# The RNN's state product as six bf16 products of parts, in a four-layer recurrent stage on one core

## The chip, the cores and the metric

The kernel runs on one core of a Trainium2 chip. The metric is the device time of one execution in microseconds (us); lower is better. A core has five engines with instruction queues of their own: TensorE (PE; its weight loads are listed apart as PEld), VectorE (DVE), ScalarE (ACT), GpSimd (POOL) and SyncE (SP), which only issues transfers here. They wait for one another through semaphores.

## What is computed

The whole program is eight layers on x of 8 sequences x 256 time steps x 128 features. The change lies in the third pair: an LSTM, a delta-rule memory whose result is added to x, and a plain RNN on that sum, each recurrent in time:

```python
def _L2_cond2_ref(x, h0, Wx, Wh, b):
    xW = jnp.einsum('ntd,dh->nth', x, Wx) + b
    def step(prev_h, xw_t):
        next_h = jnp.tanh(prev_h @ Wh + xw_t)
        return (next_h, next_h)
    _, hs = jax.lax.scan(step, h0, jnp.swapaxes(xW, 0, 1))
    return jnp.swapaxes(hs, 0, 1)
...
x = x + _L2_attn_ref(_L2_cond_ref(x, cond, ...LSTM...), ...delta rule...)
x = x + _L2_ffn_ref(_L2_cond2_ref(x, cond, Wx, Wh, b), ...)
```

Here the state is 128 features x 8 sequences, all in float32.

## The kernel before

The layers run as stages, one after the other. `recurrent_stages` (tag l2r in the trace) runs four of them at once in waves of 16 time steps (TC = 16): in *body* k the LSTM works on wave k, the projections of its output on wave k-1, the delta rule on wave k-2, the output of the delta rule (its squares, the cell, the product with w_out) on wave k-3, the RNN on wave k-4 (`waves`). There are 16 waves, so the LSTM runs in bodies 0 to 15, the delta rule in 2 to 17, the output in 3 to 18 and the RNN in 4 to 19. Every body is a loop over 16 steps, and the order of each engine's instructions is written out by hand; a step on one engine goes through the layers in a fixed order, and each instruction waits for the semaphores of what it needs.

TensorE's order in a step: `retrieve` (L427, the delta rule reads its state), in step 0 `rnn_inputs` for the first column of the new wave (L398, which needs `add_out`), `rnn_product` (L404), `spread_delta` (L439, waits until VectorE has masked the rows), `lstm_products` (L388, 24 small bf16 products, wait for the split of h), then pieces of inputs, projections and output that have no hurry, and `values` (L413) of the next step.

VectorE's order: in step 0 `add_out` (L859), `masked` (L788, the rows from d_ps), `lstm_h` and `split_h` (L760 to L782, the LSTM's state and its three bf16 parts), `summed` (L796, two halves, pre = outer product + beta times state), `project`, `output` (among them the reduce L839 in steps 0, 1, 2, 3, 4, 6, 7, 9, the cell L848 in step 10, the transpose L854 in step 11), `lstm_cell` (L750, L753).

ScalarE: pieces of `project` and `output`, `rnn_tanh` (L555), `new_state` (L548, two halves), `lstm_gates`, `lstm_tanh`. GpSimd: `kept` (L641, beta times state, two halves, starts when the new state's half is there), pieces of `project`, in step 4 `save` (L722).

The LSTM already multiplies in parts. Its weights are split once at the start, on GpSimd (L725 to L731): high part, rest, middle part, low part, each bf16; its state is split on VectorE in every step. `high(ap)` views the upper 16 bits of a float32 tile as bf16. While GpSimd has nothing else to do (bodies 0 and 1) `split_alone` (L766, L768) takes both inputs from SBUF; later `split_h` goes through PSUM. The RNN's product is one float32 matmul of r_wh with the state of the step before in `r_ring`; it waits only for `r_ready`, which `rnn_tanh` raises.

At the start of the stage GpSimd clears three buffers behind the weight split (L732 to L734), and the last of these raises `consts_ready`, for which TensorE's `lstm_bias` (L358) waits.

Of the kernel before, what the change touches and what calls it, by code (L numbers as in the profile page):

```python
# [258 lines left out]
def recurrent_stages(nc, tag, x, y, wx, wh, bias, w_in, w_tok, w_q, beta_bias, w_out, sel_v, mask_r, mask_k, mask_q, mask_l, gate_sel,  # L259
# [8 lines left out]
    with ExitStack() as stack:  # L268
# [27 lines left out]
        selv_bf = mem.sb("selv_bf", [P, P], BF16)  # L296

        r_ring = mem.sb("r_ring", [P, SLOTS, B])

        lstm_ps = [mem.ps(f"lstm_ps{n}", [P, CHUNK]) for n in "ab"]  # L300
        d_ps, m_ps = (mem.ps(n, [P, CHUNK]) for n in ("d_ps", "m_ps"))
# [7 lines left out]
                 "kn_ready", "kn_stored", "kn_loaded", "v_stored", "beta_done", "beta_stored", "top_ready", "v_rested", "mid_ready",  # L309
                 "v_split", "v_loaded", "knt_psum", "knt_ready", "kn_spread", "q_spread", "outer_ready", "d_psum", "row_ready",  # L310
                 "o_psum", "bs_ready", "sq_ready", "sig_ready", "sq_sq_ready", "cell_done", "cell_turned",
                 "out_psum", "x_added", "r_psum", "r_ready", "y_saved")
        s = {n: mem.sem(n) for n in names}
        pre_ready, state_ready = ([mem.sem(f"{n}_{h}") for h in "ab"] for n in ("pre_ready", "state_ready"))
        beta_loaded = [mem.sem(f"beta_loaded{q}") for q in range(BETA_SLOTS)]
# [12 lines left out]
        def rnn_at(n, count=1):  # L328
            half, slot = (1, n % TC - 1) if 1 <= n % TC <= TCH else (0, (n - TCH - 1) % TC)
            at = (4 * TCH + slot) * B  # L330
            return lstm_ps[half][:, at:at + count * B]
# [18 lines left out]
        with nc.Block() as block:  # L350

            @block.tensor
            def _(pe):
# [46 lines left out]
                                     start=lo > 0 and not has_bias(w + 4, int(lo == 1)), stop=False, skip_group_check=True)  # L400

                def rnn_product(n):
                    pe.wait_ge(s["r_ready"], n + 1)
                    nc.tensor.matmul(rnn_at(n), r_wh, r_ring[:, (n - 1) % SLOTS, :], start=False, stop=True,  # L404
                                     skip_group_check=True).then_inc(s["r_psum"], 1)

                def values(n):
                    if n % TC == 0:
# [88 lines left out]
                for g in range(4):  # L497
                    lstm_inputs(0, 0, g)
                pe.wait_ge(s["w_split"], 4)
                for k in range(BODIES + 1):  # L500
                    lstm, proj, delta, out, rnn = waves(k)
                    for step in range(TC):
                        final = k == NTC + 2 and step == 0
                        n = (k - 2) * TC + step
                        if n == 0:
                            values(0)
                        if delta is not None or final:
                            retrieve(n)
                        if rnn is not None:
                            if step == 0:  # L510
                                rnn_inputs(rnn, 0, 1)
                            rnn_product(rnn * TC + step)
                        if delta is not None:
                            spread_delta(n)
                        if lstm is not None:
                            if rnn is not None and step in (0, TCH):
                                pe.wait_ge(s["r_ready"], rnn * TC + step + 2)
                            lstm_products(lstm * TC + step)
                        if step % TCH == 0 and has_bias(k, int(step == 0)):
                            lstm_bias(*((k, 1) if step == 0 else (k + 1, 0)))  # L520
                        if rnn is not None and step == 0:
                            rnn_inputs(rnn, 1, TCH + 1)
                        if rnn is not None and step == TCH:
                            rnn_inputs(rnn, TCH + 1, TC)
                        if lstm is not None:
                            lstm_pieces(lstm, step, rnn)
                        if proj is not None:
                            project(proj, step)
                        if out is not None:
                            output(out, step)  # L530
                        if delta is not None and n + 1 < T:
                            values(n + 1)
# [100 lines left out]
            def _(pool):  # L633
# [95 lines left out]
                nc.gpsimd.tensor_copy(w_part[1][:, :], w_rest[:, :]).then_inc(s["w_split"], 1)  # L729
                pool.wait_ge(s["w_split"], 3)  # L730
                nc.gpsimd.tensor_tensor(w_part[2][:, :], w_rest[:, :], w_part[1][:, :], ALU.subtract).then_inc(s["w_split"], 1)  # L731
                nc.gpsimd.memset(kn_rows[:, :, :], 0.0)  # L732
                nc.gpsimd.memset(v_rows[:, :, :, :], 0.0)
                nc.gpsimd.memset(kq[:, 0, :, :, :, :], 0.0).then_inc(s["consts_ready"], 1)  # L734
# [12 lines left out]
            def _(dve):  # L747
# [15 lines left out]
                def split_alone(n):  # L763
                    h = h_ring[:, n % SLOTS, :]
                    dve.wait_ge(s["h_ready"], n + 2)
                    nc.vector.tensor_tensor(h_rest[:, :], h, high(h), ALU.subtract).then_inc(s["rest_ready"], 1)  # L766
                    dve.wait_ge(s["rest_ready"], n + 2)
                    nc.vector.tensor_tensor(h_low[:, :], h_rest[:, :], high(h_rest[:, :]), ALU.subtract).then_inc(s["low_ready"], 1)  # L768

                def split_h(n):  # L770
# [9 lines left out]
                    nc.vector.tensor_copy(h_mid[:, :], high(rest)).then_inc(s["mid_h_ready"], 1)  # L780
                    dve.wait_ge(s["mid_h_ready"], count)
                    nc.vector.tensor_tensor(h_low[:, :], rest, h_mid[:, :], ALU.subtract).then_inc(s["low_ready"], 1)  # L782

                def masked(n):
                    dve.wait_ge(s["d_psum"], n + 1)
# [87 lines left out]
                                        ALU.subtract).then_inc(s["bias_split"], 1)  # L873
                nc.vector.tensor_copy(selv_bf[:, :], sel_v).then_inc(s["consts_ready"], 1)
                split_alone(-1)
                for k in range(BODIES + 1):
                    lstm, proj, delta, out, rnn = waves(k)
                    for step in range(TC):
# [10 lines left out]
                            split_h(before)  # L889
                        if delta is not None:  # L890
                            summed(n)
                        if proj is not None:
                            project(proj, step)
                        if out is not None:
# [2298 lines left out]
```

## Time and profile before

| | us |
|---|---|
| median of 3 runs | 3102.73 (3099.69 to 3107.6) |
| the profiled execution | 3105.41 |
| its span, first to last instruction | 3103.6 |
| busy: PE / PEld / DVE / ACT / POOL | 2646.9 / 1930.7 / 1749.9 / 1104.7 / 749.8 |
| stage l2r in the span | 1256 to 2300 |

The span is the time from the first to the last instruction of the profiled execution; its own time is 1.8 us longer. Busy times are shares of the whole program, in which the touched stage is one third. An engine's busy time says nothing of who waits for whom, and a busy TensorE counts pipelined matmuls with modelled ends. Inside the stage one therefore reads the timeline of a step and the idle time that stands in brackets behind an instruction, with what ended it.

### The profile page before, as it was taken

How to read it: one execution, taken by the hardware profiler on the slowest of the kernel's cores; microseconds unless marked ns; L12 is line 12 of the kernel's file. 1: busy time of each engine (PE TensorE's matmuls, PEld its weight loads, DVE VectorE, ACT ScalarE, POOL GpSimd, SP SyncE). 2: the span in 40 equal slices, each digit the busy share in tenths (PEclk: the TensorE clock that was granted, in tenths of full speed). 3: DMA queues.
4: the chain of work that ended last, by engine and by line, in shares of the span. 5: the costliest groups of instructions: out<-in, count | busy, mean ns of one | idle time of the engine just before them, and what ended most of it. 6: DMA issues, size and time to landing. Idle time of an engine off the chain costs nothing. (4 is left out here: it accounts for less than half of the span.)

```text
span 3103.6 us, 91162 instructions
## 1 busy us (share of the span) xinstructions
PE 2646.9 (85%) x36709; PEld 1930.7 (62%) x36709; DVE 1749.9 (56%) x7289; ACT 1104.7 (36%) x3936; POOL 749.8 (24%) x1225
## 2 busy tenths in 40 slices
PE   5998888872898889679999999999866878999998
PEld 3556666661555666556777777777543546677774
DVE  3544555556454544456666666666434775566674
ACT  1332333330233223234444444444435433333332
POOL 2110000001120000155555565555523320000000
PEclk9995555555799689555555555555556985799998
DMA  2000000000000000155454454445310000000000
GB/s 85 3 2 2 2 2 3 2 2 37 2 2 2 0 0 0 66 101 95 71 101 89 71 91 93 78 83 100 79 41 1 2 2 2 2 3 2 2 3 14
DMA packets 223764, 103.88 MB, mean 33 GB/s; under 512 B 89472, under 2 KB 220544, under 8 KB 222464
## 3 DMA queue, kind: packets, MB, share of 16 engines
q1 hardware_dynamic: 223360, 98.23, 15.6%
q8 instruction: 286, 4.69, 0.6%
q14 instruction: 118, 0.97, 0.1%
HBM read 89.81 MB, written 8.39 MB: 32 GB/s over the span
## 5 line engine op out<-in xcount | busy, mean ns | idle before, releaser
L641 POOL TENSOR_TENSOR l2r_beta_s<-l2r_state,l2r_beta_f 128x256 f32<-128x256 f32 x512 | 365.2, 734 | 392.7 <-ACT l2r_state L548 371.3
L548 ACT ACTIVATE l2r_state<-l2r_pre 128x256 f32<-128x256 f32 x512 | 191.7, 417 | 267.0 <-DVE l2r_pre L796 267.0
L796 DVE TENSOR_TENSOR l2r_pre<-l2r_o_ps,l2r_beta_s 128x256 f32<-128x256 f32 x512 | 193.8, 420 | 71.1 <-PE l2r_o_ps L439 40.2
L439 PE MATMUL l2r_o_ps<-l2r_rows,l2r_outer 32*128 32x128 f32 x2048 | 207.8, 497 | 13.5 <-DVE l2r_rows L788 13.5
L140 PE MATMUL l0r_bank<-main_x,l0r_wx_half 128*128 128x32 f32 (+2 forms) x480 | 150.0, 413 | 60.5 <-ACT l0r_out_gate L196 59.9
L427 PE MATMUL l2r_d_ps<-l2r_state,l2r_kq 128*32 128x128 f32 x2056 | 176.5, 421 | 13.2 <-ACT l2r_state L548 12.6
L140 PEld LDWEIGHTS l0r_bank<-main_x,l0r_wx_half 128*128 128x128 f32 x480 | 118.7, 311 | 81.7 <-ACT l0r_out_gate L196 79.5
L788 DVE TENSOR_TENSOR l2r_rows<-l2r_d_ps,main_even_layers 128x128 f32<-128x128 f32 x257 | 75.0, 292 | 152.1 <-PE l2r_d_ps L427 150.1
L439 PEld LDWEIGHTS l2r_o_ps<-l2r_rows,l2r_outer 32*128 32x128 f32 x2048 | 132.4, 307 | 33.5 <-DVE l2r_rows L788 28.0
L1785 PEld LDWEIGHTS l3r_bank<-main_x,l3r_wx_half 128*128 128x128 f32 x480 | 96.0, 226 | 91.4 <-issue 46.2
L194 ACT ACTIVATE l0r_gates<-l0r_bank 128x24 f32<-128x24 f32 x256 | 48.9, 191 | 237.0 <-PE l0r_bank L152 237.0
L152 PE MATMUL l0r_bank<-l0r_h_ring,l0r_w_part 128*128 128x8 bf16 x2304 | 102.6, 170 | 35.7 <-DVE l0r_h_ring L238 28.0
L228 DVE SCALAR_TENSOR_TENSOR l0r_both<-l0r_gates 128x16 f32<-128x16 f32 x256 | 44.8, 175 | 152.5 <-ACT l0r_gates L194 152.5
L1924 ACT ACTIVATE l3r_gates<-l3r_bank 128x24 f32<-128x24 f32 x256 | 48.9, 191 | 225.6 <-PE l3r_bank L1797 225.6
L152 PEld LDWEIGHTS l0r_bank<-l0r_h_ring,l0r_w_part 128*128 128x128 bf16 x2304 | 81.5, 105 | 68.4 <-DVE l0r_h_ring L238 65.0
L1768 POOL TENSOR_SCALAR main_y<-l3r_h_ring 128x128 f32<-128x128 f32 x16 | 8.4, 528 | 475.3 <-DVE l3r_h_ring L2078 475.3
L124 POOL TENSOR_SCALAR main_y<-l0r_h_ring 128x128 f32<-128x128 f32 x16 | 10.3, 644 | 441.8 <-DVE l0r_h_ring L238 441.8
L1785 PE MATMUL l3r_bank<-main_x,l3r_wx_half 128*128 128x32 f32 (+2 forms) x480 | 94.7, 293 | 15.4 <-ACT l3r_out_gate L1926 14.8
L1298 DVE TENSOR_REDUCE l1a_block_top<-l1a_s_ps 128x6 f32<-128x768 f32 x64 | 61.3, 958 | 80.3 <-PE l1a_s_ps L1151 80.3
L1797 PE MATMUL l3r_bank<-l3r_h_ring,l3r_w_part 128*128 128x8 bf16 x2304 | 99.2, 168 | 8.3 <-DVE l3r_h_ring L2078 5.7
L1298 DVE TENSOR_REDUCE l0a_block_top<-l0a_s_ps 128x6 f32<-128x768 f32 x64 | 61.3, 958 | 78.6 <-PE l0a_s_ps L1151 78.6
L2068 DVE SCALAR_TENSOR_TENSOR l3r_both<-l3r_gates 128x16 f32<-128x16 f32 x256 | 44.4, 173 | 107.7 <-ACT l3r_gates L1924 106.7
(577 smaller groups left out, 7323.7 us busy)
## 6 DMA issues: line engine op xcount, KB each, us to landing
l2r_beta_f<-l2r_beta_store SPq DMA_DIRECT2D x256, 256.0 KB, 7.2
main_odd_layers<-in_l SPq DMA_DIRECT2D x1, 4826.5 KB, 15.1
main_odd_layers<-in_l SPq DMA_DIRECT2D x1, 3672.0 KB, 16.3
l2r_v_store<-l2r_v_part SPq DMA_DIRECT2D x32, 96.0 KB, 3.4
l2r_v_rows<-l2r_v_store SPq DMA_DIRECT2D x16, 192.0 KB, 3.3
main_decay<-in_decay SPq DMA_DIRECT2D x1, 3072.0 KB, 10.4
main_even_layers<-in_l SPq DMA_DIRECT2D x1, 2762.5 KB, 9.6
l2r_beta_store<-l2r_beta_tok SPq DMA_DIRECT2D x64, 32.0 KB, 2.0
```

What stands on the lines that cost most here:

```text
L140: nc.tensor.matmul(into, wx_half[:, g * P:(g + 1) * P], x_b[:, :, w * LW + lo:w * LW + hi].rearrange("p b t -> p t b"), start=False, stop= ...
L152: last = nc.tensor.matmul(ifg(n, at, at + 1), w_part[part][:, g * P:(g + 1) * P], h_parts[k], start=False, stop=(k == 2), skip_group_check ...
L194: nc.scalar.activation(gates[:, 0:3 * B], ifg(n), ACT.Tanh).then_inc(s["gates_ready"], 1)
L427: last = nc.tensor.matmul(d_ps[chunk_rows(c), 0:P], kq[:, n % SLOTS, c, :, :, :].rearrange("p a b c -> p (a b c)"), state[:, c * P:(c + 1) ...
L439: last = nc.tensor.matmul(o_ps[:, c, 0:P], outer[chunk_rows(c), n // TC % 2, n % TC, :, :].rearrange("p a b -> p (a b)"), rows[chunk_rows( ...
L548: nc.scalar.activation(state[:, h * 2 * P:(h + 1) * 2 * P], pre[:, h * 2 * P:(h + 1) * 2 * P], ACT.Tanh).then_inc(state_ready[h], 1)
L641: nc.gpsimd.tensor_tensor(beta_s[:, half].rearrange("p (c i) -> p c i", i=N2), state[:, half].rearrange("p (c i) -> p c i", i=N2), beta_f[ ...
L788: nc.vector.tensor_tensor(rows[:, n % SLOTS, :, :].rearrange("p a b -> p (a b)"), d_ps[:, 0:P], mask_r, ALU.mult).then_inc(s["row_ready"], 1)
L796: nc.vector.tensor_tensor(pre[:, half].rearrange("p (c n) -> p c n", c=2), o_ps[:, 2 * h:2 * h + 2, 0:P], beta_s[:, half].rearrange("p (c ...
L1298: nc.vector.tensor_reduce(block_top[:, :, 2 * p:2 * p + 2, r].rearrange("p n g -> p g n"), s_ps[:, :, 0:SPAN].rearrange("p g (n k) -> p g ...
L1785: nc.tensor.matmul(into, wx_half[:, g * P:(g + 1) * P], x_b[:, :, w * LW + lo:w * LW + hi].rearrange("p b t -> p t b"), start=False, stop= ...
L1797: last = nc.tensor.matmul(ifg(n, at, at + 1), w_part[part][:, g * P:(g + 1) * P], h_parts[k], start=False, stop=(k == 2), skip_group_check ...
```

## The change

The RNN's weights are split into three bf16 parts at the start (four more instructions on GpSimd, behind the LSTM's split and ahead of the three clears). In each step VectorE makes two more instructions behind `summed`: the rest of the RNN's new state behind its high part, and the low part behind that. The RNN's product becomes six bf16 products (high, middle and low part of the state with three, two and one part of the weights), which wait for the low part instead of `r_ready`. Two tiles for the rest and the low part, four for the weights and three semaphores are new.

```diff
+        r_rest, r_low = mem.sb("r_rest", [P, B]), mem.sb("r_low", [P, B], BF16)
+        r_w_part = [mem.sb(f"r_w_part{n}", [P, P], BF16) for n in range(3)]
+        r_w_rest = mem.sb("r_w_rest", [P, P])
...
                 def rnn_product(n):
-                    pe.wait_ge(s["r_ready"], n + 1)
-                    nc.tensor.matmul(rnn_at(n), r_wh, r_ring[:, (n - 1) % SLOTS, :], start=False, stop=True,
-                                     skip_group_check=True).then_inc(s["r_psum"], 1)
+                    pe.wait_ge(s["r_low_ready"], n + 1)
+                    r_parts = high(r_ring[:, (n - 1) % SLOTS, :]), high(r_rest[:, :]), r_low[:, :]
+                    for m in range(3):
+                        for k in range(3 - m):
+                            last = nc.tensor.matmul(rnn_at(n), r_w_part[k][:, :], r_parts[m], start=False, stop=(m == 2),
+                                                    skip_group_check=True)
+                    last.then_inc(s["r_psum"], 1)
...
                 pe.wait_ge(s["w_split"], 4)
+                pe.wait_ge(s["r_w_split"], 4)
...
                 nc.gpsimd.tensor_tensor(w_part[2][:, :], w_rest[:, :], w_part[1][:, :], ALU.subtract).then_inc(s["w_split"], 1)
+                nc.gpsimd.tensor_copy(r_w_part[0][:, :], r_wh).then_inc(s["r_w_split"], 1)
+                pool.wait_ge(s["r_w_split"], 1)
+                nc.gpsimd.tensor_tensor(r_w_rest[:, :], r_wh, r_w_part[0][:, :], ALU.subtract).then_inc(s["r_w_split"], 1)
+                pool.wait_ge(s["r_w_split"], 2)
+                nc.gpsimd.tensor_copy(r_w_part[1][:, :], r_w_rest[:, :]).then_inc(s["r_w_split"], 1)
+                pool.wait_ge(s["r_w_split"], 3)
+                nc.gpsimd.tensor_tensor(r_w_part[2][:, :], r_w_rest[:, :], r_w_part[1][:, :], ALU.subtract).then_inc(s["r_w_split"], 1)
                 nc.gpsimd.memset(kn_rows[:, :, :], 0.0)
...
+                def split_r(n):
+                    r = r_ring[:, n % SLOTS, :]
+                    dve.wait_ge(s["r_ready"], n + 2)
+                    nc.vector.tensor_tensor(r_rest[:, :], r, high(r), ALU.subtract).then_inc(s["r_rest_ready"], 1)
+                    dve.wait_ge(s["r_rest_ready"], n + 2)
+                    nc.vector.tensor_tensor(r_low[:, :], r_rest[:, :], high(r_rest[:, :]), ALU.subtract).then_inc(s["r_low_ready"], 1)
...
                 split_alone(-1)
+                split_r(-1)
...
                         if delta is not None:
                             summed(n)
+                        if rnn is not None and rnn * TC + step + 1 < T:
+                            split_r(rnn * TC + step)
                         if proj is not None:
                             project(proj, step)
```

## Rows read from the trace of the kernel before

**Rows 1.** The page, section 5 (columns as its heading says): the sums.

```profile
L796 DVE TENSOR_TENSOR l2r_pre<-l2r_o_ps,l2r_beta_s 128x256 f32<-128x256 f32 x512 | 193.8, 420 | 71.1 <-PE l2r_o_ps L439 40.2
```

**Rows 2.** Stretch table: us; busy us (instructions) per engine; PEclk; DMA share; GB/s.

```profile
1451.00:2162.00 711.00, 708.94 (x9550) 534.09 (x9546) 482.04 (x2132) 340.04 (x1332) 404.73 (x744) 0.50 0.47 86
```

**Rows 3.** Timeline (start us, us, engine, line, tiles [idle before]), body k=2, step 6.

```profile
1359.54 0.29 DVE L788 TENSOR_TENSOR l2r_rows<-l2r_d_ps,main_even_layers 128x128 f32<-128x128 f32 x1
...
1359.88 0.51 PEld L439 LDWEIGHTS l2r_o_ps<-l2r_rows,l2r_outer 32*128 32x128 f32 x8 [0.88 <-DVE l2r_rows L788]
...
1362.89 0.29 DVE L788 TENSOR_TENSOR l2r_rows<-l2r_d_ps,main_even_layers 128x128 f32<-128x128 f32 x1 [0.33 <-PE l2r_d_ps L427]
```

**Rows 4.** Timeline, body k=8, step 6, RNN running.

```profile
1710.92 0.29 DVE L788 TENSOR_TENSOR l2r_rows<-l2r_d_ps,main_even_layers 128x128 f32<-128x128 f32 x1
...
1711.30 0.52 PEld L439 LDWEIGHTS l2r_o_ps<-l2r_rows,l2r_outer 32*128 32x128 f32 x8
...
1712.10 0.40 PEld L388 LDWEIGHTS l2r_lstm_psa<-l2r_h_ring,l2r_w_part 128*128 128x128 bf16 x12 [0.29 <-DVE l2r_h_low L782]
...
1712.18 0.76 DVE L796 TENSOR_TENSOR l2r_pre<-l2r_o_ps,l2r_beta_s 128x256 f32<-128x256 f32 x2
...
1712.85 0.59 DVE L839 TENSOR_REDUCE l2r_sq<-l2r_rows 128x64 f32<-128x256 f32 x1
1713.13 1.42 POOL L641 TENSOR_TENSOR l2r_beta_s<-l2r_state,l2r_beta_f 128x256 f32<-128x256 f32 x2 [0.53 <-ACT l2r_state L548]
...
1713.60 0.18 DVE L750 TENSOR_TENSOR l2r_lstm_psa<-l2r_lstm_psa,l2r_cand_cell 128x16 f32<-128x16 f32 x1 [0.15 <-ACT l2r_cand_cell L539]
...
1714.28 0.29 DVE L788 TENSOR_TENSOR l2r_rows<-l2r_d_ps,main_even_layers 128x128 f32<-128x128 f32 x1 [0.29 <-PE l2r_d_ps L427]
```

**Rows 5.** Timeline, body k=19, the RNN alone.

```profile
2294.74 0.50 PEld L404 LDWEIGHTS l2r_lstm_psa<-l2r_r_ring,main_even_layers 128*128 128x128 f32 x2 [0.45 <-ACT l2r_r_ring L555]
...
2295.37 0.27 ACT L555 ACTIVATE l2r_r_ring<-l2r_lstm_psa,main_even_layers 128x8 f32<-128x8 f32 x1 [0.69 <-PE l2r_lstm_psa L404]
```

**Rows 6.** Timeline, body k=0, the LSTM alone.

```profile
1290.25 0.17 DVE L766 TENSOR_TENSOR l2r_h_rest<-l2r_h_ring 128x8 f32<-128x8 f32 x1
...
1290.45 0.17 DVE L768 TENSOR_TENSOR l2r_h_low<-l2r_h_rest 128x8 bf16<-128x8 f32 x1
...
1290.80 0.18 PEld L388 LDWEIGHTS l2r_lstm_psb<-l2r_h_low,l2r_w_part 128*128 128x128 bf16 x4
...
1291.11 0.17 ACT L538 ACTIVATE l2r_lstm_psb<-l2r_lstm_psb 128x24 f32<-128x24 f32 x1 [1.09 <-PE l2r_lstm_psb L388]
```

**Rows 7.** Timeline, body k=8, step 0.

```profile
1688.41 0.29 DVE L788 TENSOR_TENSOR l2r_rows<-l2r_d_ps,main_even_layers 128x128 f32<-128x128 f32 x1 [0.31 <-PE l2r_d_ps L427]
...
1688.64 0.55 PEld L404 LDWEIGHTS l2r_lstm_psa<-l2r_r_ring,main_even_layers 128*128 128x128 f32 x2
...
1689.21 0.52 PEld L439 LDWEIGHTS l2r_o_ps<-l2r_rows,l2r_outer 32*128 32x128 f32 x8
```

**Rows 8.** Timeline, body k=17, no LSTM.

```profile
2256.28 0.29 DVE L788 TENSOR_TENSOR l2r_rows<-l2r_d_ps,main_even_layers 128x128 f32<-128x128 f32 x1 [1.19 <-PE l2r_d_ps L427]
2256.68 0.52 PEld L439 LDWEIGHTS l2r_o_ps<-l2r_rows,l2r_outer 32*128 32x128 f32 x8
```

**Rows 9.** Timeline, start of the stage.

```profile
1257.85 0.15 DVE L869 TENSOR_TENSOR l2r_bias_rest<-main_even_layers 128x4 f32<-128x4 f32 x1
1257.90 0.61 POOL L729 CAST l2r_w_part<-l2r_w_rest 128x512 bf16<-128x512 f32 x1
...
1258.59 1.15 POOL L731 TENSOR_TENSOR l2r_w_part<-l2r_w_rest,l2r_w_part 128x512 bf16<-128x512 f32 x1
...
1258.65 1.11 DVE L766 TENSOR_TENSOR l2r_h_rest<-l2r_h_ring 128x8 f32<-128x8 f32 x1
...
1263.94 0.37 PE L358 MATMUL l2r_lstm_psa<-l2r_gate_bf,l2r_bias_t 12*128 12x256 bf16 x1 [5.02 <-POOL l2r_kq L734]
```

**Rows 10.** Timeline, body k=8, step 10.

```profile
1727.05 0.68 DVE L848 TENSOR_TENSOR l2r_cell<-l2r_sq_sq,l2r_sq_sig 128x512 f32<-128x512 f32 x1
```

More of the change, by code:

```diff
@@ L311, in recurrent_stages @@
                  "o_psum", "bs_ready", "sq_ready", "sig_ready", "sq_sq_ready", "cell_done", "cell_turned",
-                 "out_psum", "x_added", "r_psum", "r_ready", "y_saved")
+                 "out_psum", "x_added", "r_psum", "r_ready", "r_rest_ready", "r_low_ready", "r_w_split", "y_saved")
         s = {n: mem.sem(n) for n in names}
```

## The prediction, made blind

> **What bounds the kernel now.** First the page: of a span of 3103.6 us its costliest groups lie in the stage l2r, among them the sums L796, 512 of 0.42 us [rows 1]. Then the stretch table: this stage, which the change touches, runs from 1256 to 2300, and while its four layers overlap TensorE is busy 708.94 of 711 us at a granted clock of 0.50, its lower level, 1.2 GHz [rows 2]. That busy share tempts to "every product cut is time won". The timeline of single steps says otherwise, and a control is in the trace itself: a body is 16 steps; bodies k=2 and 3 run LSTM and delta rule without the RNN, k=4 to 15 with it. A step is measured from one start of L788 (the masked rows) to the next. Step 6 takes 1362.89 - 1359.54 = 3.35 us without the RNN product [rows 3] and 1714.28 - 1710.92 = 3.36 with it [rows 4]. Taken over all starts of L788, the medians of bodies k=5 to 14 agree with body k=3 to 0.01 us at 14 of the 16 positions (176 starts; the two pairs of step 6 stand in the rows); only step 0 (4.57 against 3.79) and step 8 (4.15 against 3.66) differ, and step 8 carries another `rnn_inputs`, which the change leaves alone. Why: the order on TensorE is retrieve, RNN product, spread. The product sits exactly where TensorE waits for VectorE to mask the rows. L439's weight load comes 0.34 us after the start of L788 without the product [rows 3], 0.38 with it [rows 4], and that delay (0.03 before rounding) is not seen in the step, because the LSTM products L388 behind L439 wait for the split of h anyway: they load 1.18 after L788, released by L782 [rows 4].
>
> So a cheaper product can be worth something only where it isn't in that shadow: step 0 of a body, bodies 16 and 17 (no LSTM), bodies 18 and 19 (RNN alone).
>
> **The change part by part.**
>
> *The product.* One float32 product is two loads and two matmuls, 0.50 us of loads [rows 5]. Of the small bf16 products four loads take 0.18 us, pitch some 0.027 [rows 6]; six are 0.24 us of loads, with some 0.32 to the last matmul's end.
> - In 15 of 16 steps of the 12 bodies k=4 to 15: 0, by the control. Below zero 0.03 x 180 = 5.4 us, if L439 does set the step after all.
> - Step 0: L404 begins 0.23 us after L788 because `rnn_inputs` of the new wave stands before it, and L439 comes only 0.80 after L788 [rows 7], where 0.34 would do. The float32 loads hold it 0.57 (1688.64 to 1689.21); six bf16 ones let it load after about 0.25. Gain 0.32, and since the split of h would let L388 load 1.18 after L788, nearly all of it counts: 14 bodies (k=4 to 17) x 0.31 = -4.3 us.
> - Bodies 16, 17, other steps: L439 comes 0.40 after L788 [rows 8], and without LSTM the step is the chain rows, spread, sum, tanh, retrieve. 0.06 x 30 = -1.8 us.
>
> *The split on VectorE*: two instructions per step, the second waiting for the first, placed behind the two sums L796. Nearest rows of the same form (two SBUF inputs, 128x8) are L766 and L768: 0.17 us each, 0.20 from start to start [rows 6]. The second L796 begins at s = 1712.18 + 0.76 - 0.42 = 1712.52 [rows 1, 4]; the next instruction, L839, 0.33 later [rows 4]. So the first split stands at s+0.33, the second at s+0.53, the follower at s+0.60: everything behind moves 0.27 us. Queued behind are the reduce L839 (8 of 16 steps), project and output pieces, and the LSTM cell L750. L839 then ends at s+1.19 where L750 stands at s+1.08 now; after it VectorE idles 0.29 before the next L788 [rows 4]. The slip of some 0.1 to 0.2 fits. Step 5 idles less (0.10), but there L813 already waits for GpSimd and ends at the same time; steps 12 to 15 have no output piece. Price 0; +3 us if a step or two spills. TensorE's new wait (`r_low`, s+0.70) precedes its use at about s+1.6 [rows 4], a cover of 0.8 us.
>
> *GpSimd at the start*: four more instructions of 128 columns before the memsets whose semaphore L358 waits for; TensorE idles 5.02 us there [rows 9], so all of it counts. 512 columns take 0.61 (cast) and 1.15 (subtract) [rows 9]; the subtract-like L641 with 256 takes some 0.73 (two in 1.42) [rows 4], so 128 give about 0.52; a cast about 0.30. With 0.07 between: +1.9 us. Ends: a quarter of the 512-column times, 0.9; all of them, 3.7. I take 1.9, since two lengths are shown.
>
> *RNN alone (32 steps, k=18, 19).* Here product, tanh, product is the chain: 0.96 us (the idle 0.69 and busy 0.27 of L555), of it 0.63 from load to tanh (2294.74 to 2295.37) [rows 5]. New: load to tanh 0.36 (four products: 1290.80 to 1291.11 = 0.31 [rows 6], two more 0.05), tanh 0.27, hand-over 0.03, split 0.20 + 0.17, hand-over 0.05: 1.08. +0.12 for each of the 26 steps at this pace: +3.1. In step 10 of k=18 ScalarE's sigmoid and square of sq (0.62 each) stand ahead of the RNN's tanh and now start after the reduce of step 9, which the splits keep in step: +1.0. Steps 12 to 15 and both steps 0, where TensorE sets the pace, give back about 0.6. Together +3.5 (2 to 6).
>
> **Sum**: -4.3 - 1.8 + 1.9 + 3.5 = -0.7 us. The profiled execution took 3105.4 us (span 3103.6 and 1.8 around it), 2.7 above the median 3102.7; so 3104.7 against it, and 3102 against the median.
>
> **The shared port, the term that can break this.** L766 alone takes 0.17 us [rows 6]; L766 at 1258.65, begun 0.06 after GpSimd's subtract L731, takes 1.11 and ends 0.02 after it [rows 9]. L869, also with two SBUF inputs, began 0.05 before GpSimd's L729 and took its usual 0.15 [rows 9]. So a VectorE instruction that comes second stands until GpSimd's is done. GpSimd's L641 begins at 1713.13 = s+0.61 [rows 4], in every step (s+0.68 in every fourth). My second split, at s+0.53, comes 0.08 before it: it passes, by a lead that the row at 0.05 covers.
>
> The Trainium skill, SBUF — State Buffer, section "Who interferes with whom", states that a VectorE instruction with two SBUF inputs contends with a GpSimd instruction that reads SBUF, and that issue order decides who blocks. Both rows of this trace agree; by that rule alone the change is in danger in every step, and the lead of 0.08 us is all that stands against it. What it would cost is rival 2.
>
> **Rivals.**
> 1. *Step 10 loses the port.* L848 (cell, two SBUF inputs, 0.68 us) stands at s+0.33 today [rows 10]. It moves to s+0.60, a dead heat with L641. If it loses it starts at about s+1.20 and ends at s+1.88; L750 slips 0.73, the h product some 0.5 after the slack: 12 bodies x 0.5 = +6, 3108. For it: a lead of 0.01 is no lead. Against: GpSimd's request finds the second split in the port, and L848 is queued right behind that.
> 2. *The second split loses the port in every step* (slower). Decides from 0.08 us: a later first split, or a hand-over above 0.04, is enough. Then it ends with the first L641 at s+1.37, L839 at s+1.88, L750 at s+1.80: 0.5 us in steps 3, 6, 7, 9, 0.6 in step 10, 0.9 in step 5 (L813 then waits for the second L641), some 0.3 in steps 1, 8, 11 whose slack is 0.6 to 1.1: 4.4 x 12 = +53, 3155. Against: the 0.05 row.
> 3. *The 0.03 count in every step* (L439, above): 3102 - 5 = 3097. For: bodies 16, 17 follow such a chain. Against: 14 positions equal to 0.01 with and without the product.
> 4. *The products don't get cheaper*: if six small ones cost what the float32 one did, the 4.3 and 1.8 go and RNN alone adds 0.28 x 32 more: 3117. Against: the pitch of 0.027 at the same clock [rows 6].
>
> **How the numbers follow.** A measurement of this kernel can tell about 0.3%, 9 us. Forecast (3102) 0.50, rival 1 (3108) 0.22, rival 2 (3155) 0.13, rival 3 (3097) 0.11, rival 4 (3117) 0.04. The predicted time is the forecast's, 3102. Range 3094 (rival 3 with the low end of start and RNN alone) to 3114 (rival 1 with the high ends, +2 and +2, and the spread of the median); outside lie rivals 2 and 4, 0.17. Faster than 3093.4: 0.05, for gains in steps that I put at nothing. Slower than 3112: rivals 2 and 4 and the upper edge of rival 1, 0.19. Same: 0.76.
>
> **What would show it.** Right: steps 1 to 7 of the middle bodies keep their periods, step 0 falls from 4.57 to about 4.26, the second split ends before L641 in each step, L358 starts 1.9 us later after the stage's beginning, the RNN-alone step is 1.08. Rival 2 shows as split instructions of 0.5 us and more that end with GpSimd's L641; rival 1 as L848 at 1.2 us. Wrong altogether if the granted clock of the stage leaves 0.50.

## The result and the profile after

The changed kernel took 3106.31 us (median of 20 runs), the kernel before 3101.21 beside it: ratio 1.0016, 95% interval 1.0009 to 1.0023. It is 5 us slower, 0.16%. The time lies inside the range of 3094 to 3114, but the prediction's sum said -0.7, and the sign is the other one: the result stands next to rival 1 (3108) and not to the forecast (3102).

The profiled spans hide this: 3103.6 before, 3102.6 after. The stage l2r, measured from the first to the last of its own instructions, tells it: 1043.5 us before, 1049.6 after. The rest of the program, whose code is the same, took 2060.2 and 2053.0, and over all kernels below it lies between 2048.6 and 2060.2 without any order; its last stretch alone shows why a single span is no measure. Two lines of the stretch table (columns as in [rows 2]), the first of before, the second of after; they start 7 us apart so that both hold nearly the same work (670 and 665 matmuls):

```profile
3008.00:3097.00 89.00, 81.69 (x670) 49.87 (x666) 47.19 (x187) 22.72 (x71) 1.06 (x2) 0.92 0.00 1
```
```profile
3015.00:3097.00 82.00, 75.73 (x665) 46.61 (x662) 46.08 (x185) 22.68 (x71) 1.06 (x2) 1.00 0.00 1
```

The granted clock there was 0.92 in one execution and 1.00 in the other, and the stretch took 89 us and 82. So below, the stage and its steps are compared; a median of runs follows them only to a few us.

In the middle of the stage, the stretch of [rows 2] now reads (stretch table of after):

```profile
1451.00:2162.00 711.00, 667.65 (x10297) 481.42 (x10296) 522.03 (x2506) 334.15 (x1331) 408.37 (x743) 0.50 0.47 86
```

TensorE has lost 41 us of busy time (708.94 to 667.65), VectorE has gained 40 (482.04 to 522.03), the clock is still 0.50, and the stage is 6 us longer: TensorE's busy time bounds nothing here.

An ordinary step keeps its period. Step 6 of body k=8, as in [rows 4] (timeline of after):

```profile
1713.80 0.29 DVE L810 TENSOR_TENSOR l2r_rows<-l2r_d_ps,main_even_layers 128x128 f32<-128x128 f32 x1
...
1715.02 0.76 DVE L818 TENSOR_TENSOR l2r_pre<-l2r_o_ps,l2r_beta_s 128x256 f32<-128x256 f32 x2
...
1715.69 0.16 DVE L802 TENSOR_TENSOR l2r_r_rest<-l2r_r_ring 128x8 f32<-128x8 f32 x1
1715.88 0.17 DVE L804 TENSOR_TENSOR l2r_r_low<-l2r_r_rest 128x8 bf16<-128x8 f32 x1
1715.97 0.59 DVE L861 TENSOR_REDUCE l2r_sq<-l2r_rows 128x64 f32<-128x256 f32 x1
1715.97 1.42 POOL L649 TENSOR_TENSOR l2r_beta_s<-l2r_state,l2r_beta_f 128x256 f32<-128x256 f32 x2 [0.51 <-ACT l2r_state L556]
...
1716.48 0.17 DVE L765 TENSOR_TENSOR l2r_lstm_psa<-l2r_lstm_psa,l2r_cand_cell 128x16 f32<-128x16 f32 x1
...
1717.15 0.29 DVE L810 TENSOR_TENSOR l2r_rows<-l2r_d_ps,main_even_layers 128x128 f32<-128x128 f32 x1 [0.29 <-PE l2r_d_ps L434]
```

L810 to L810 is 3.35 us, as before. (Lines of after: L810 is L788 of before, L818 L796, L861 L839, L649 L641, L765 L750, L870 L848, L434 L427, L446 L439, L556 L548, L563 L555; in the experiments the same lines shift by a few more.) The splits L802 and L804 take 0.16 and 0.17 and pass ahead of GpSimd's L649; the slip of everything behind them is absorbed.

Step 10 is the exception. The same view of body k=10:

```profile
1848.24 0.75 DVE L818 TENSOR_TENSOR l2r_pre<-l2r_o_ps,l2r_beta_s 128x256 f32<-128x256 f32 x2
...
1848.91 0.15 DVE L802 TENSOR_TENSOR l2r_r_rest<-l2r_r_ring 128x8 f32<-128x8 f32 x1
1849.10 0.17 DVE L804 TENSOR_TENSOR l2r_r_low<-l2r_r_rest 128x8 bf16<-128x8 f32 x1
1849.19 1.86 POOL L649 TENSOR_TENSOR l2r_beta_s<-l2r_state,l2r_beta_f 128x256 f32<-128x256 f32 x2 [1.94 <-ACT l2r_state L556]
1849.21 1.25 DVE L870 TENSOR_TENSOR l2r_cell<-l2r_sq_sq,l2r_sq_sig 128x512 f32<-128x512 f32 x1
...
1850.39 0.17 DVE L765 TENSOR_TENSOR l2r_lstm_psb<-l2r_lstm_psb,l2r_cand_cell 128x16 f32<-128x16 f32 x1
```

The cell L870 comes 0.02 behind L649 and takes 1.25 us where L848 took 0.68 [rows 10]; the LSTM's L765 queues behind it, at s+1.81 instead of s+1.07 (s is the start of the second sum, as in the prediction). L649's two halves, 1.42 in the step above, take 1.86 here: its second half in turn waits for the cell. By line (duration min/median/max, first and last start):

```profile
L870 DVE TENSOR_TENSOR l2r_cell<-l2r_sq_sq,l2r_sq_sig x16: 682/1254/1255, 1432.7 to 2282.0; 128x512 f32<-128x512 f32 x16
```

Of the 16 cells, 13 start 0.017 to 0.022 us behind L649 and take 1.25; one (k=6, where VectorE pauses 0.35 us before it) comes 0.37 behind the first half and waits for its rest (0.90). In k=3, without splits, the cell is 0.28 ahead as before (0.68); in k=18 GpSimd has no L649 (0.69).

In step 11 the first split loses too: in all 12 bodies it takes 0.34 to 0.37 instead of 0.16 and ends 0.02 behind another product of GpSimd, L670, during which it began. In e9_waits_first below, where step 10 is not late, that split waits as well (0.41 in the median) and step 11 takes 3.69 us, 0.02 more than before; so what step 11 loses here it has from step 10.

Step 0 and the RNN alone (k=19), the terms in which the products count; [rows 7] and [rows 5] are their lines of before:

```profile
1691.55 0.29 DVE L810 TENSOR_TENSOR l2r_rows<-l2r_d_ps,main_even_layers 128x128 f32<-128x128 f32 x1 [0.31 <-PE l2r_d_ps L434]
1691.63 0.34 PEld L410 LDWEIGHTS l2r_lstm_psa<-l2r_r_ring,l2r_r_w_part 128*128 128x128 bf16 x3
...
1692.07 0.52 PEld L446 LDWEIGHTS l2r_o_ps<-l2r_rows,l2r_outer 32*128 32x128 f32 x8
```
```profile
2298.13 0.27 ACT L563 ACTIVATE l2r_r_ring<-l2r_lstm_psb,main_even_layers 128x8 f32<-128x8 f32 x1 [0.82 <-PE l2r_lstm_psb L410]
2298.43 0.17 DVE L802 TENSOR_TENSOR l2r_r_rest<-l2r_r_ring 128x8 f32<-128x8 f32 x1 [0.72 <-ACT l2r_r_ring L563]
2298.63 0.17 DVE L804 TENSOR_TENSOR l2r_r_low<-l2r_r_rest 128x8 bf16<-128x8 f32 x1
2298.85 0.16 PEld L410 LDWEIGHTS l2r_lstm_psa<-l2r_r_ring,l2r_r_w_part 128*128 128x128 bf16 x3 [0.42 <-DVE l2r_r_low L804]
...
2299.21 0.27 ACT L563 ACTIVATE l2r_r_ring<-l2r_lstm_psa,main_even_layers 128x8 f32<-128x8 f32 x1 [0.81 <-PE l2r_lstm_psa L410]
```

In step 0 the spread L446 loads 0.52 after the masked rows instead of 0.80. In the second fence the loop of 1.08 us runs tanh, split, split, six products, tanh.

All kernels of the study, in us. Body: median of k=5 to 14. Steps 10 and 11: mean period in those bodies. Alone: median period of the RNN-alone steps. Start: from the stage's first instruction to the bias product (L358 of before). "Run" is the median of the runs, with the ratio to the kernel before measured beside it.

| kernel | stage | body | step 10 | step 11 | alone | start | run | ratio, 95% interval |
|---|---|---|---|---|---|---|---|---|
| before | 1043.5 | 59.29 | 3.35 | 3.67 | 0.953 | 7.95 | 3101.2 | |
| after | 1049.6 | 59.50 | 3.67 | 3.83 | 1.09 | 9.57 | 3106.3 | 1.0009 to 1.0023 |
| e1_cell_reduce | 1045.4 | 59.06 | 3.36 | 3.69 | 1.09 | 9.56 | 3103.0 | 0.9993 to 1.0018 |
| e2_cell_first | 1056.0 | 59.91 | 4.09 | 3.83 | 1.09 | 9.56 | 3120.8 | 1.0040 to 1.0079 |
| e3_split_late | 1104.6 | 63.33 | 4.08 | 4.01 | 1.09 | 9.55 | 3161.1 | 1.0170 to 1.0205 |
| e4_products_only | 1032.2 | 59.00 | 3.37 | 3.67 | 0.680 | 9.56 | 3089.0 | 0.9944 to 0.9974 |
| e5_split_only | 1053.2 | 59.79 | 3.70 | 3.83 | 0.953 | 9.56 | 3109.4 | 1.0013 to 1.0039 |
| e6_start_parts | 1043.5 | 59.47 | 3.67 | 3.83 | 0.951 | 7.96 | 3101.9 | 0.9994 to 1.0015 |
| e8_early10 | 1045.2 | 59.10 | 3.44 | 3.67 | 1.09 | 9.56 | 3100.6 | 0.9984 to 1.0011 |
| e7_all | 1039.7 | 59.13 | 3.44 | 3.67 | 0.950 | 7.97 | 3091.6 | 0.9967 to 0.9993 |
| e9_waits_first | 1043.9 | 59.00 | 3.35 | 3.69 | 1.09 | 9.57 | 3095.8 | 0.9965 to 0.9996 |
| e10_waits_parts | 1041.4 | 59.00 | 3.35 | 3.70 | 0.951 | 7.96 | 3096.4 | 0.9982 to 0.9999 |

In every kernel, before included, some bodies are 0.2 to 1.6 us longer than their neighbours; they are in the stage column and not in the medians. Most are at changing places; k=11 is among them in the changed kernel and six of the experiments, with a pause of VectorE of 0.35 us in its steps 4 and 12 that no other engine ends.

### The profile page after: what moved, and what is told of

The parts are those of the page before. It is cut to its first block and busy times, and to the rows that moved or that the text cites. A ratio compares the mean times of both kernels' runs of the same rounds, so it can differ in the third digit from the quotient of the medians.

```text
span 3102.6 us, 93721 instructions
## 1 busy us (share of the span) xinstructions
PE 2588.2 (83%) x37728; PEld 1860.2 (60%) x37733; DVE 1812.0 (58%) x7801; ACT 1099.5 (35%) x3936; POOL 755.9 (24%) x1229
## 5 line engine op out<-in xcount | busy, mean ns | idle before, releaser
L649 POOL TENSOR_TENSOR l2r_beta_s<-l2r_state,l2r_beta_f 128x256 f32<-128x256 f32 x512 | 369.1, 742 | 385.5 <-ACT l2r_state L556 366.5
L556 ACT ACTIVATE l2r_state<-l2r_pre 128x256 f32<-128x256 f32 x512 | 191.7, 417 | 303.2 <-DVE l2r_pre L818 303.2
L446 PE MATMUL l2r_o_ps<-l2r_rows,l2r_outer 32*128 32x128 f32 x2048 | 207.3, 496 | 52.6 <-DVE l2r_rows L810 48.9
L818 DVE TENSOR_TENSOR l2r_pre<-l2r_o_ps,l2r_beta_s 128x256 f32<-128x256 f32 x512 | 193.8, 420 | 59.0 <-PE l2r_o_ps L446 34.1
L434 PE MATMUL l2r_d_ps<-l2r_state,l2r_kq 128*32 128x128 f32 x2056 | 176.8, 421 | 13.1 <-ACT l2r_state L556 12.4
L446 PEld LDWEIGHTS l2r_o_ps<-l2r_rows,l2r_outer 32*128 32x128 f32 x2048 | 131.9, 305 | 85.7 <-DVE l2r_rows L810 85.4
L810 DVE TENSOR_TENSOR l2r_rows<-l2r_d_ps,main_even_layers 128x128 f32<-128x128 f32 x257 | 74.8, 291 | 133.7 <-PE l2r_d_ps L434 131.2
```

The costliest lines, as they stand in the source:

```text
L434: last = nc.tensor.matmul(d_ps[chunk_rows(c), 0:P], kq[:, n % SLOTS, c, :, :, :].rearrange("p a b c -> p (a b c)"), state[:, c * P:(c + 1) ...
L446: last = nc.tensor.matmul(o_ps[:, c, 0:P], outer[chunk_rows(c), n // TC % 2, n % TC, :, :].rearrange("p a b -> p (a b)"), rows[chunk_rows( ...
L556: nc.scalar.activation(state[:, h * 2 * P:(h + 1) * 2 * P], pre[:, h * 2 * P:(h + 1) * 2 * P], ACT.Tanh).then_inc(state_ready[h], 1)
L649: nc.gpsimd.tensor_tensor(beta_s[:, half].rearrange("p (c i) -> p c i", i=N2), state[:, half].rearrange("p (c i) -> p c i", i=N2), beta_f[ ...
L810: nc.vector.tensor_tensor(rows[:, n % SLOTS, :, :].rearrange("p a b -> p (a b)"), d_ps[:, 0:P], mask_r, ALU.mult).then_inc(s["row_ready"], 1)
L818: nc.vector.tensor_tensor(pre[:, half].rearrange("p (c n) -> p c n", c=2), o_ps[:, 2 * h:2 * h + 2, 0:P], beta_s[:, half].rearrange("p (c ...
```

## The experiments

The theory: the splits themselves fit into each step, but in step 10 they push the cell, which reads two operands from SBUF, behind GpSimd's L641 (L649 of after) at the port that the two engines share. The rivals: VectorE has no room for the splits in step 10, port or not (busy); TensorE's new wait makes the step late (wait).

**Cell with one operand.** In step 10:

```diff
-nc.vector.tensor_tensor(cell..., sq_sq[:, :, :], sq_sig[:, :, :], ALU.mult)
+nc.vector.tensor_reduce(cell[:, :], sq_sq[...].unsqueeze(2), AX_X, ALU.add)
```

> The changed kernel, with the cell of step 10 (L848 of the kernel before) made by an instruction of VectorE that reads one operand from SBUF, a reduce over an axis of length one, in place of the product of two. It copies the squares, so the factor of the sigmoid is left out of the result; place, size and semaphores stay. Theory port (the cell's two inputs come to the shared port 0.01 us behind GpSimd's L641 and stand until it is done): the cell takes about 0.7 us again in every body instead of 1.25, steps 10 and 11 of the middle bodies go from 3.67 and 3.83 back to 3.35 and 3.67, and the stage loses 12 x 0.47 = 5.7 us: about 3100.6 against 3106.3 of the changed kernel. Rival busy (VectorE simply has no room for 0.27 us of splits in step 10, port or not): the steps stay at 3.67 and 3.83, the time at 3106.

Measured: steps 10 and 11 fall to 3.36 and 3.69, a body to 59.06. The stage loses 4.2 us, less than the 5.7 expected; more of its bodies are long ones (the first 60.68 against 59.72 in after). Timeline of body k=10:

```profile
1851.19 0.17 DVE L804 TENSOR_TENSOR l2r_r_low<-l2r_r_rest 128x8 bf16<-128x8 f32 x1
1851.28 1.41 POOL L649 TENSOR_TENSOR l2r_beta_s<-l2r_state,l2r_beta_f 128x256 f32<-128x256 f32 x2 [1.93 <-ACT l2r_state L556]
1851.30 0.69 DVE L870 TENSOR_REDUCE l2r_cell<-l2r_sq_sq 128x512 f32<-128x512 f32 x1
```

The instruction stands at the same place, 0.02 behind L649, and takes 0.69; L649 keeps its 1.41. So VectorE has the room, and the rival busy falls: the product of two operands waits, the reduce of one does not. The edit changes the operation along with the number of operands. That it is the operands is borne out by L765 in the step 6 above, a TENSOR_TENSOR as well, with one operand in PSUM: in the changed kernel 191 of its 256 runs lie inside an L649, and none takes more than 0.19 us.

**Splits without their use, and products without the splits.** In rnn_product:

```diff
 # e5_split_only: the product of the kernel before; VectorE waits for its own splits
-pe.wait_ge(s["r_low_ready"], n + 1)
-... six matmuls
+pe.wait_ge(s["r_ready"], n + 1)
+nc.tensor.matmul(rnn_at(n), r_wh, r_ring[:, (n - 1) % SLOTS, :], ...)
```
```diff
 # e4_products_only
-pe.wait_ge(s["r_low_ready"], n + 1)
+pe.wait_ge(s["r_ready"], n + 1)
 ... six matmuls as in the changed kernel
-if rnn is not None and rnn * TC + step + 1 < T:
-    split_r(rnn * TC + step)
```

> The split without its use: the loop makes the float32 product of the kernel before, which waits for the tanh alone, while VectorE makes both splits at their place and GpSimd splits the weights at the start; nobody on TensorE waits for the splits. This prices the splits by themselves. Theory port: step 10 and 11 of the middle bodies lose 0.47 as in the changed kernel (5.7 us), the start 1.6, step 0 stays at 4.57, the RNN alone stays at 0.95 a step except step 10 of body 18: about +7.3 to +8.5 against the kernel before, 3109. Rival wait (TensorE's new wait for the last part of the split, not VectorE's work, makes step 10 late): step 10 stays 3.35, only the start counts, 3103.

> The changed kernel without the splits in the loop: the six bf16 products stay and wait for the tanh alone. The lower two parts of the state stay those of the initial state, so the result lacks them. This prices the products by themselves. By the steps of the prediction: step 0 gains 0.27 to 0.31 in 14 bodies (-4), bodies 16 and 17 gain 0.06 in 30 steps (-1.8), GpSimd's start costs 1.6, step 10 loses nothing (theory port and rival busy alike), and the RNN alone falls from 0.95 to about 0.70 us a step, 26 x 0.25 = -6.5. Sum -10.7 against the kernel before: about 3090.5. If step 10 stayed long here, the products or their place on TensorE would be the cause and both theories would fall.

With the splits alone, step 10 is late (3.70, 3.83) though TensorE waits for none of them: the rival wait falls. The cell by line, in this kernel:

```profile
L868 DVE TENSOR_TENSOR l2r_cell<-l2r_sq_sq,l2r_sq_sig x16: 681/1256/1259, 1431.5 to 2285.4; 128x512 f32<-128x512 f32 x16
```

The stage is 9.7 us above before (7.3 to 8.5 expected): 1.6 start, 6.4 up to step 256, 1.7 in the RNN alone, where step 10 of k=18 costs 1.1 and step 13 another 0.6. With the products alone the stage is 11.3 us below before (10.7 expected), the RNN alone runs at 0.680, step 10 at 3.37. The products are as cheap as costed; what the change loses, it loses by the splits, those of the state in the loop and that of the weights at the start (1.6).

**Where the splits stand.** Behind the cell in step 10, and, in all steps, behind project and output:

```diff
 # e2_cell_first: step 10 only; e3_split_late: every step
-split_r(rnn * TC + step)
 if proj is not None: project(proj, step)
 if out is not None: output(out, step)
+split_r(rnn * TC + step)
 if lstm is not None: lstm_cell(before + 1)
```

> The changed kernel, with the two splits of step 10 placed behind the cell instead of ahead of it; nothing is left out. Theory port: the cell stands at 0.33 us after the start of the second sum's end again, ahead of GpSimd's L641, and takes 0.68; but now the splits, two SBUF inputs each, come when L641 has begun: the first ends with its first half, the second with its second half or right behind it, some 0.8 us later than without GpSimd. The LSTM's cell behind them is as late as now or later: steps 10 and 11 together lose 0.5 to 1.1 us a body against the kernel before, so 0 to 7 us worse than the changed kernel, 3106 to 3113. Rival busy: the order of the same work makes no difference, splits 0.17 each, steps 10 and 11 as in the changed kernel within 0.05, 3106.

> The changed kernel with the splits of every step behind the project and output pieces instead of ahead of them; nothing is left out. In 9 of 16 steps a piece of 0.2 to 0.7 us then stands ahead of them, so they come to the port when GpSimd's L641 (1.42 us for two) has begun. Theory port (rival 2 of the prediction, made to happen): the first split ends with the first half of L641, the second with or behind its second half, and the LSTM's cell L750 behind them slips; 0.5 us and more in most of those steps, 12 bodies x 4 to 8 us = 50 to 100 us, 3150 to 3200. Theory busy: the same instructions in another order, 0 to 5 us, about 3106 to 3111.

With the cell first, step 10 of body k=10 (timeline):

```profile
1853.72 0.68 DVE L870 TENSOR_TENSOR l2r_cell<-l2r_sq_sq,l2r_sq_sig 128x512 f32<-128x512 f32 x1
1854.01 1.67 POOL L649 TENSOR_TENSOR l2r_beta_s<-l2r_state,l2r_beta_f 128x256 f32<-128x256 f32 x2 [1.93 <-ACT l2r_state L556]
1854.32 0.69 DVE L802 TENSOR_TENSOR l2r_r_rest<-l2r_r_ring 128x8 f32<-128x8 f32 x1
1855.05 0.65 DVE L804 TENSOR_TENSOR l2r_r_low<-l2r_r_rest 128x8 bf16<-128x8 f32 x1
```

The cell passes, and two instructions of 0.16 us take 0.69 and 0.65, each until a half of L649 is done. Steps 10 and 11 together cost 0.90 more than before (0.5 to 1.1 expected), and the stage is 6.4 us above after (0 to 7 expected). The profiled execution took 3112.3; the median of three runs, 3120.8, lies above the expected 3106 to 3113, and the two longer ones were not profiled.

With the splits late in every step, they lose nearly everywhere. By line:

```profile
L802 DVE TENSOR_TENSOR l2r_r_rest<-l2r_r_ring x256: 151/504/693, 1254.1 to 2353.7; 128x8 f32<-128x8 f32 x128
```
```profile
L804 DVE TENSOR_TENSOR l2r_r_low<-l2r_r_rest x256: 166/646/656, 1254.3 to 2353.9; 128x8 bf16<-128x8 f32 x128
```

The medians rise from 0.157 and 0.167 to 0.504 and 0.646, the body to 63.33, the stage by 61 us over before. That is rival 2 of the prediction made to happen (53 us were its price). The place of two instructions of 0.16 us decides 55 us of the stage (1104.6 against 1049.6 in after); the time is the median of two runs.

**Mending the start, the RNN alone, and step 10.**

```diff
 # e6_start_parts
-    ... four instructions of the weight split ahead of the three memsets
+    ... the same four behind the memsets; TensorE waits for them in rnn_product(0)
-pe.wait_ge(s["r_low_ready"], n + 1)
 for m in range(3):
+    pe.wait_ge(s[("r_ready", "r_rest_ready", "r_low_ready")[m]], n + 1)
     for k in range(3 - m): ... matmul
```
```diff
 # e8_early10: step 10 of bodies with delta rule and output; e7_all is both
+split_r(rnn * TC + step)
 summed(n)
-split_r(rnn * TC + step)
```

> The changed kernel with two of its costs moved off the path; nothing is left out. The split of the RNN's weights on GpSimd stands behind the clears for which TensorE waits, and TensorE waits for it only at its first RNN product; and the six products wait part by part, three for the tanh, two for the first split, one for the second. If the start is what the prediction says, L358 comes 1.6 us sooner after the stage's begin (7.95 instead of 9.57). If the RNN alone is the chain tanh, split, split, products, tanh, then five of six loads leave it, 5 x 0.027 = 0.13 us a step: 1.08 to about 0.95, 26 x 0.13 = -3.4 us. Steps 10 and 11 stay long. About 3101.3. Rival (the chain is not bound by the loads but by the hand-over of the last part): the RNN alone stays at 1.08, 3104.7.

> The changed kernel, with the two splits of step 10 (in bodies that run both delta rule and output) placed ahead of the sums instead of behind them; nothing is left out. Theory port: the cell follows the second sum directly again, about 0.27 us ahead of GpSimd's L641, and takes 0.68; steps 10 and 11 of the middle bodies fall from 3.67 and 3.83 to 3.35 to 3.5 and 3.67, if the splits hold the sums up by 0 to 0.2. That is -3.3 to -5.7 us against the changed kernel: 3100.6 to 3103. Rival busy (the same 0.37 us of VectorE's time in the same step): step 10 and 11 stay 0.47 above the kernel before, 3106.

> Both mends together: weights split behind the clears, products waiting part by part, and the splits of step 10 ahead of the sums; nothing is left out. If the three costs are separate they add: -1.6 (start), -3.4 (RNN alone) and -3.3 to -5.7 (step 10) against the changed kernel, 3095.6 to 3098, some 3 to 6 us below the kernel before. Rival: if step 10 is only moved and not mended, 3101.

The start goes back to 7.96 and the RNN alone to 0.951. Timeline of e6_start_parts there:

```profile
2294.76 0.27 ACT L564 ACTIVATE l2r_r_ring<-l2r_lstm_psa,main_even_layers 128x8 f32<-128x8 f32 x1 [0.68 <-PE l2r_lstm_psa L412]
2295.06 0.17 DVE L803 TENSOR_TENSOR l2r_r_rest<-l2r_r_ring 128x8 f32<-128x8 f32 x1 [0.58 <-ACT l2r_r_ring L564]
2295.08 0.16 PEld L412 LDWEIGHTS l2r_lstm_psa<-l2r_r_ring,l2r_r_w_part 128*128 128x128 bf16 x3 [0.44 <-ACT l2r_r_ring L564]
...
2295.48 0.10 PEld L412 LDWEIGHTS l2r_lstm_psa<-l2r_r_low,l2r_r_w_part 128*128 128x128 bf16 x1
...
2295.71 0.27 ACT L564 ACTIVATE l2r_r_ring<-l2r_lstm_psa,main_even_layers 128x8 f32<-128x8 f32 x1 [0.68 <-PE l2r_lstm_psa L412]
```

Three products now load beside the splits, and one load is left behind the last part: 0.95 us, the old pace of the float32 product, no better. With the splits ahead of the sums in step 10 (e8_early10) the cell takes 0.680 in the median; step 10 keeps 0.08 us, since the sums start 0.20 to 0.27 later than before. Both together give a stage of 1039.7 (9.9 below after, 8.3 to 10.7 expected) and a run that is faster than before, ratio 0.9967 to 0.9993. Its 3091.6 lies below the expected 3095.6 to 3098; of the 9 us to before the stage shows 3.8.

**Three waits.** Measured to the thousandth, body k=10 of after has the second sum's start at s, the splits at s+0.331 and s+0.521, L649 at s+0.612 and the cell at s+0.629, 0.108 behind the second split; the reduce L861 follows that split by 0.084 in the other steps. Between split and cell the trace has an instruction of VectorE's queue, one of the cell's three waits (by line):

```profile
L869 DVEq EVENT_SEMAPHORE  x15: 49/50/50, 1492.1 to 2281.9; - x15
```

So the waits were moved, and nothing else:

```diff
+if out is not None and step == 10:    # ahead of the splits
+    dve.wait_ge(s["sig_ready"], out + 1)
+    dve.wait_ge(s["sq_sq_ready"], out + 1)
+    if out >= 1: dve.wait_ge(s["cell_turned"], out)
 split_r(rnn * TC + step)
 ...
-    (the same three waits directly ahead of the cell)
```

> The changed kernel with nothing moved but three waits: those of the cell in step 10 (for its sigmoid, its squares and its last transposed block, all over by then) stand ahead of the two splits instead of between the splits and the cell. In the changed kernel the cell starts 0.108 us after the start of the second split, where other followers of that split start 0.084 after it, and comes to the port 0.017 behind GpSimd's L641. Theory port, narrow form (a few hundredths decide, and the cell's own waits are 0.024 of them): the cell starts 0.007 us ahead of L641, goes first and takes 0.68; steps 10 and 11 fall by 0.47 - 0.3 or more, a body from 59.50 to 59.1 to 59.2 us, the time to about 3101 to 3102. If a lead of 0.007 is not enough, or the 0.024 belong to the cell's size and not to its waits, the cell takes 1.25 again, bodies stay at 59.50 and the time at 3106; then a lead between 0.007 and 0.025 us (the smallest with which a second split passed) is what it takes, or the start didn't move.

> The three mends in their cheapest form: weights split behind the clears, products waiting part by part, and in step 10 the cell's three waits ahead of the splits; nothing is left out. If the lead of a few thousandths holds when the rest of the step is built a little differently, the stage is that of the kernel with the waits alone (1043.9 us) less 1.6 (start) and 26 x 0.13 = 3.4 (RNN alone): 1038.9, against 1043.5 of the kernel before, so 4 to 5 us below it, 3096 to 3098. Rival (so small a lead is luck of one kernel): the cell is behind again, bodies at 59.47, stage 1043.5, time as before, 3101.

Timeline of e9_waits_first, body k=10:

```profile
1842.47 0.17 DVE L804 TENSOR_TENSOR l2r_r_low<-l2r_r_rest 128x8 bf16<-128x8 f32 x1
1842.56 0.68 DVE L866 TENSOR_TENSOR l2r_cell<-l2r_sq_sq,l2r_sq_sig 128x512 f32<-128x512 f32 x1
1842.56 1.96 POOL L649 TENSOR_TENSOR l2r_beta_s<-l2r_state,l2r_beta_f 128x256 f32<-128x256 f32 x2 [1.93 <-ACT l2r_state L556]
```

The cell starts 0.085 behind the split, 0.004 to 0.008 us ahead of L649 in all 14 bodies with splits and L649, and goes first in all 14; now GpSimd waits (1.96). That costs the step nothing: the LSTM's L765 behind the cell stands at s+1.21, not s+1.81. Step 10 is back at 3.35, the body at 59.00, the stage 5.8 us below after; the time, 3095.8, is below the expected 3101 to 3102. With the other two mends (e10_waits_parts) the lead is again 0.004 to 0.008 and all 14 pass; the stage is 1041.4 (1038.9 expected, one body is 1.6 us long). All three of e7_all, e9_waits_first and e10_waits_parts have ratios to the kernel before whose interval lies below 1. The stage shows 3.8 us of that for e7_all and 2.1 for e10_waits_parts, and nothing for e9_waits_first (1043.9 against 1043.5), whose 6 us lie outside it, in stages with the same code, as far as its one profile tells; so that they are no slower than before is shown, and which is best is not settled.

## Why the prediction was wrong, point by point

The terms of its sum, in us of the stage (before to after):

| term | predicted | measured |
|---|---|---|
| start | +1.9 | +1.6 (7.95 to 9.57) |
| step 0 of 14 bodies | -4.3 | -3.6 (0.273 x 12, 0.27 in k=16, 0.01 in k=17) |
| bodies 16, 17, other steps | -1.8 | -1.8, and +0.3 in their step 10 |
| ordinary steps of k=4 to 15 | 0 | 0 but for steps 10, 11: 0.474 x 12 = +5.7 |
| RNN alone | +3.5 | +3.85 |
| sum | -0.7 | +6.2 |

The last line of the measured column is the difference of the two stages; the terms above it add to 6.05, the rest are the long bodies. Of the 6.9 us between the two sums, 6.0 are step 10 with what it carries into step 11, 0.7 the smaller gain of step 0, 0.35 the RNN alone; the start was 0.3 cheaper than estimated.

**The step that failed** is the one that put the price of the splits at 0 in step 10. Its rival 1 had everything: the place (L848 against L641, "a dead heat"), the price (0.5 a body, 0.474 measured) and the outcome, 3108; it was given 0.22 and the forecast 0.50. That the time still lies in the range is owed to this rival, not to the sum. What tipped it was the argument that GpSimd's request would find the second split in the port with L848 queued right behind. The runs show no such favour: with the second split ahead of both, a cell 0.017 us behind L649 loses and one 0.004 ahead wins. The lead of 0.01 that the prediction had worked out would have been enough. What misplaced the cell was its slip, sized at 0.27: it is 0.30 (0.331 to 0.629), because the cell's own wait, an instruction of 0.05 us in VectorE's queue, no longer hides behind the 0.42 us of the second sum but stands behind 0.17 us of a split. Without it the slip is the predicted one (e9_waits_first: s+0.604 to 0.608), and the cell passes. That instruction was to be seen in the trace of before at the cell's place (by line); only its cost was hidden there:

```profile
L847 DVEq EVENT_SEMAPHORE  x15: 49/50/10166, 1489.1 to 2266.7; - x15
```

**What held.** The control between bodies with and without the RNN product: 15 of 16 positions did not notice cheaper products (e4_products_only: 59.00 a body against 59.29, of which 0.27 are step 0). The second split passes, at s+0.52 and 0.09 ahead of L649, so rival 2 did not come (what loses in step 11 is the first split, to another product, and at 0.02 us); e3_split_late shows that its mechanism and price were real. Rival 3 (0.03 in every step) and rival 4 (products no cheaper) fell: steps 1 to 7 kept their periods to 0.003 in the median, and e4_products_only runs the RNN alone at 0.680. Step 10 of k=18 went as worked out: the reduce of step 9, which used to run ahead of the RNN, now queues behind that step's splits, and ScalarE's sigmoid and square and then the tanh behind it (timeline of after):

```profile
2279.58 0.17 DVE L804 TENSOR_TENSOR l2r_r_low<-l2r_r_rest 128x8 bf16<-128x8 f32 x1
2279.66 0.64 DVE L861 TENSOR_REDUCE l2r_sq<-l2r_rows 128x32 f32<-128x128 f32 x2
...
2280.34 0.63 ACT L620 ACTIVATE l2r_sq_sig<-l2r_sq 128x512 f32<-128x512 f32 x1 [0.99 <-DVE l2r_sq L861]
2280.87 0.61 ACT L621 ACTIVATE l2r_sq_sq<-l2r_sq 128x512 f32<-128x512 f32 x1
2281.39 0.25 ACT L563 ACTIVATE l2r_r_ring<-l2r_lstm_psa,main_even_layers 128x8 f32<-128x8 f32 x1
```

That step went from 1.21 to 2.31 us (+1.0 predicted, +1.1 measured); without the splits it is 1.20, with the splits behind the pieces 1.23. At the start GpSimd's four instructions took 0.29 (cast) and 0.43 (subtract), where 0.30 and 0.52 were estimated.

Open: what makes single bodies up to 1.6 us longer, and what moves the rest of the program by up to 12 us from one execution to the next.

## What to carry to other kernels

When an edit shifts an engine's queue by some tenths, follow every two-operand instruction behind it to the nearest start of the engine it shares a port with; where the two come within a few hundredths, count the waits in the queue too, and give the losing order at least the weight of the winning one. A dead heat that was lost can be mended without touching the work: move satisfied waits ahead, move the shifted instructions to a part of the step where the other engine is idle, or give the late instruction a single operand. An engine's busy time alone is neither a bound nor a gain: here TensorE lost 41 us of work and the stage grew by 6.

## What the runs showed of the hardware that was not expected

The order at the port is settled by hundredths, and in these runs always the same way. By the starts in the trace, a cell 0.017 to 0.022 us behind lost in 40 of 40 bodies (after, e5_split_only and e6_start_parts: 1.25 us instead of 0.68), one 0.004 to 0.008 ahead won in 28 of 28 (e9_waits_first, e10_waits_parts); no run lies between. The Trainium skill (SBUF — State Buffer, section "Who interferes with whom") says that issue order decides who blocks; these runs agree, down to that difference. The loser is either engine: GpSimd's pair takes 1.42 us undisturbed, 1.67 and 1.96 behind a cell that came first, 1.86 when its second half meets a cell that lost to its first. A reduce with one operand of the same 128x512 takes 0.686 us beside GpSimd, as long as the product of two when that is undisturbed (0.682), and delays nobody (e1_cell_reduce: L649 keeps 1.41); the same section of the Trainium skill says that a reduce never contends on trn2, and this run agrees. A wait that is long satisfied can still cost time when it is an instruction of its own in VectorE's queue: behind a split of 0.17 us the next instruction comes 0.084 after the split's start without one or with one of 0.02 us (L827, L832, L841, L876), and 0.108 with one of 0.05 (the cell, and the reduce L861 in step 0); behind a sum of 0.42 even that costs nothing (0.331).
